# A four-layer selective-scan stack with attention behind it: other stage slots, another start order, a shorter last layer, and a residual sum made by TensorE

**Profile.** The page is one execution under the profiler, slowest core; times in us unless marked ns, Lnnn a source line. Parts: engine busy times, 40 slices in busy tenths (PEclk is TensorE's granted clock), DMA queues, the critical chain, the costliest instruction groups (busy, mean ns, idle before and its releaser), DMA issues. The chain is left out here.

```text
span 985.4 us, 11588 instructions
## 1 busy us (share of the span) xinstructions
PE 809.9 (82%) x3124; PEld 504.4 (51%) x3124; DVE 773.1 (78%) x1366; ACT 640.1 (65%) x1408; POOL 634.5 (64%) x558
## 2 busy tenths in 40 slices
PE   3687888977877888788778887867899999989978
PEld 1244545544544554455445553433566665558953
DVE  1179988989989889999898898996587877847723
ACT  2467868777878677778696786754566666635423
POOL 1069989989999989998899899997200000013300
PEclk9869999999999899989998999898899999999979
DMA  2557524416416324244162342500000000000000
GB/s 72 193 190 271 215 74 175 168 59 208 162 55 246 112 108 162 94 181 162 56 216 90 131 162 78 191 1 0 1 1 1 1 0 1 1 1 1 1 0 21
DMA packets 16082, 95.14 MB, mean 97 GB/s; under 512 B 3188, under 2 KB 5592, under 8 KB 7832
## 3 DMA queue, kind: packets, MB, share of 16 engines
q1 hardware_dynamic: 16024, 94.48, 26.9%
HBM read 93.30 MB, written 1.18 MB: 96 GB/s over the span
## 5 line engine op out<-in xcount | busy, mean ns | idle before, releaser
L1259 POOL TENSOR_TENSOR hc<-hs,bc 128x640 f32<-128x640 f32 x256 | 397.9, 1555 | 29.5 <-DVE hs L1118 26.9
L1343 PE MATMUL psum<-hc,ident 128*128 128x320 f32 x1024 | 331.5, 461 | 59.3 <-POOL hc L1259 59.1
L1343 PEld LDWEIGHTS psum<-hc,ident 128*128 128x128 f32 x1024 | 199.7, 201 | 179.1 <-POOL hc L1259 101.2
L1250 POOL TENSOR_TENSOR drive<-uu,bc 128x320 f32<-128x320 f32 x256 | 224.6, 878 | 39.4 <-DVE uu L1133 39.4
L1118 DVE TENSOR_TENSOR_SCAN hs<-psum,drive 128x320 f32<-128x320 f32 x256 | 209.0, 816 | 48.1 <-ACT psum L937 44.9
L1111 DVE TENSOR_TENSOR_SCAN hs<-drive,psum 128x320 f32<-128x320 f32 x256 | 205.7, 803 | 0.0
L937 ACT ACTIVATE psum<-dt,nega 128x320 f32<-128x320 f32 x256 | 133.6, 522 | 73.8 <-DVE hs L1118 72.5
L1301 PE MATMUL psum<-hn,wtap 128*128 128x320 f32 x256 | 98.2, 517 | 49.8 <-DVE xi L1151 45.0
L946 ACT ACTIVATE drive<-dt,nega 128x320 f32<-128x320 f32 x256 | 138.5, 547 | 0.0
L1128 DVE TENSOR_TENSOR psum<-psum,bc 128x320 f32<-128x320 f32 x256 | 122.4, 478 | 1.5
L384 POOL COPY dt<-hs 128x256 f32<-128x256 f32 (+1 forms) x8 | 3.1, 397 | 182.9 <-DVE hc L353 170.4
(11 more groups left out here) (148 smaller groups left out, 1163.3 us busy)
## 6 DMA issues: line engine op xcount, KB each, us to landing
bc<-x_scratch SPq DMA_DIRECT2D x64, 1280.0 KB, 6.4
wtap<-w_taps SPq DMA_DIRECT2D x4, 512.0 KB, 7.6
win<-w_in SPq DMA_DIRECT2D x4, 256.0 KB, 6.8
wq<-w_q SPq DMA_DIRECT2D x2, 512.0 KB, 8.9
wo<-w_o SPq DMA_DIRECT2D x2, 512.0 KB, 12.9
x_scratch<-xd SPq DMA_DIRECT2D x16, 40.0 KB, 1.5
h<-xT SPq DMA_DIRECT2D x1, 512.0 KB, 4.2
wout<-w_out SPq DMA_DIRECT2D x4, 128.0 KB, 5.9
```

The lines of the kernel that those rows point to most:

```text
L1250: pool.tensor_tensor(dbu1[:, s % NBUF, :], uu1[:, n % 2, :], row(n, s, 1), ALU.mult)\
L1259: pool.tensor_tensor(hc[:, s % NBUF], hs[:, s % NBUF], c_s, ALU.mult).then_inc(S["hc_ready"], 1)
L1343: i = mm(bank(Y_BANK + hf), ident[:, :], hc[:, s % NBUF, hf, :], start=False, stop=s == STATES - 1)
```

**Starting point.**

| what | value |
|---|---|
| median of three runs | 988.32 us (986.79 to 989.27) |
| the profiled execution | 987.34 us, span 985.4 us |
| busy: TensorE (PE) | 809.9 us, 82% |
| busy: VectorE (DVE) | 773.1 us, 78% |
| busy: ScalarE (ACT) | 640.1 us, 65% |
| busy: GpSimd (POOL) | 634.5 us, 64% |
| granted TensorE clock, mean | 0.944 |

**Reference program.**

```python
p = silu(ctx @ pre_w1) @ pre_w2
h = concatenate([p, x], axis=1)                 # 64 + 256 tokens
for l in range(4):
    h = h + mamba_block(rmsnorm(h, norm_w[l]), ...)
x = rmsnorm(h, final_norm_w)[:, 64:, :]

def mamba_block(x, ...):                        # INNER 256 channels, STATES 16
    xi, z = split(x @ ip_w.T)
    xi = silu(causal_conv4(xi) + cb)
    dt, Bm, Cm = split(xi @ xp_w.T)
    dt = softplus(dt @ dtp_w.T + dtp_b)
    # h_t = exp(dt*A) * h_(t-1) + dt*B*xi ;  y_t = sum over states of h_t * C_t
    y = scan(...) + xi * D
    return (y * silu(z)) @ op_w.T
```

**Patch.**

- The stages of `tail`, `head` and `gate_of` become functions of their own and get other slots: the multiply that gives half 0 of `xi` goes from slot 11 to slot 10 and half 1 from 15 to 14; the masked pick of the softplus from 10 to 11; the sigmoid of the convolution is made in one slot; the last factor of the gate moves into the next step.
- Ahead of the first scan, steps 0 and 1 are written out in another order: the two convolution halves of step 0 get a bank each, its z product goes ahead of the projected rows, and half 1 of step 1's convolution comes behind the first scan factors. The input loads are split over two semaphores, and the second layer's weights are loaded and scaled at the start.
- In the last layer, z, the gate, the product with C, the sum and the output projection leave out the 64 leading columns.
- The residual: TensorE adds `ident` times `h` into the output projection's bank, and ScalarE copies the bank to `h`; VectorE's add goes away.

The core of the diff (`first_col(T)` is the first column of the views named with `lo`):

```diff
+        def z_bank(n):
+            return Y_BANK if n == 0 else Q_STAGE
+        def conv_bank(n, hf):
+            return P_STAGE if n == 0 and hf else Q_STAGE
...
+        def first_col(T):
+            return PREP if T // BATCH == LAYERS - 1 else 0
...
-            for dst, src in ((ctx_sb[:, :], ctxT), (pw1[:, :], pre_w1), (pw2[:, :], pre_w2),
-                             (par[:, :, :], params.rearrange("l p k -> p l k")),
-                             (h[:, :, PREP:TOK], xT.rearrange("d (b t) -> d b t", b=BATCH)), (fn[:, :], fnorm)):
-                sp.dma_start(dst, src).then_inc(S["loads"], 16)
+            for dst, src in ((ctx_sb[:, :], ctxT), (pw1[:, :], pre_w1), (pw2[:, :], pre_w2)):
+                sp.dma_start(dst, src).then_inc(S["pre_loaded"], 16)
+            for dst, src in ((par[:, :, :], params.rearrange("l p k -> p l k")), (fn[:, :], fnorm),
+                             (h[:, :, PREP:TOK], xT.rearrange("d (b t) -> d b t", b=BATCH))):
+                sp.dma_start(dst, src).then_inc(S["x_loaded"], 16)
...
             load_in(0)
             load_pre(0)
             load_post(0)
+            load_in(1)
...
-                if T == -1:
-                    load_in(1)
...
+            def dt_abs(n):
+                act.wait_ge(S["dtp_ready"], n + 1)
+                wait(act, S["c3_ready"], n)
+                A(u[:, :, :], bank2(Q_STAGE), ACT.Abs).then_inc(S["abs_ready"], 1)
+                wait(act, S["rlc_ready"], n)
+                A(rl[:, :, :], bank2(Q_STAGE), ACT.Relu).then_inc(S["rl_ready"], 1)
...
+            def dt_poly(n):
+                act.wait_ge(S["sqr_ready"], n + 1)
+                if n == 0:
+                    act.wait_ge(S["row_ready"], n + 1)
+                elif live(n - 2):
+                    act.wait_ge(S["h_ready"], BATCH + n - 1)
+                else:
+                    act.wait_ge(S["hn_ready"], n + 2)
+                A(bank2(P_STAGE), c3[:, :, :], ACT.Copy, bias=13.0 / 16).then_inc(S["q_ready"], 1)
...
+            def residual(T):
+                b, lo = T % BATCH, first_col(T)
+                act.wait_ge(S["op_ready"], T + 1)
+                A(h[:, b, lo:], bank(R_STAGE, lo), ACT.Copy).then_inc(S["h_ready"], 1)
             def out_square(b):
...
+            square(0)
+            rstd_of(0)
+            square(1)
+            conv_exp(0, 0)
+            conv_sigmoid(0, 0)
+            conv_exp(0, 1)
+            conv_sigmoid(0, 1)
+            rstd_of(1)
+            z_copy(0)
+            rows_copy(0)
+            diagonal(0)
+            dt_abs(0)
+            dt_exp(0)
+            dt_square(0)
+            dt_poly(0)
+            dt_mask(0)
+            conv_exp(1, 0)
+            dt_log(0)
+            conv_sigmoid(1, 0)
+            dt_relu(0)
+            dt_copy(0)
+            da0_of(0, 0)
+            da0_of(0, 1)
+            da1_of(0, 0)
+            conv_exp(1, 1)
+            conv_sigmoid(1, 1)
+            for T in range(STEPS):
+                tail, head = live(T + 1), live(T + 2)
                 for s in range(STATES):
-                    if live(T):
+                    if T or s:
                         da1_of(T, s)
-                        if s + 2 < STATES:
-                            da0_of(T, s + 2)
-                    if live(T + 1) and s == STATES - 1:
+                    if s + 2 < STATES:
+                        da0_of(T, s + 2)
+                    elif s == STATES - 1 and tail:
                         da0_of(T + 1, 0)
                         da0_of(T + 1, 1)
-                    if live(T + 1):
-                        tail(s, T + 1)
-                    if live(T + 2):
-                        head(s, T + 2)
-                    if live(T):
-                        gate_of(s, T)
-                    if s == 2 and live(T + 1) and (T + 1) % BATCH == 0:
+                    if s == 0 and head:
+                        square(T + 2)
+                    if s == 1 and tail:
+                        rows_copy(T + 1)
+                        z_copy(T + 1)
+                    if s == 2 and T:
+                        gate_sigmoid(T - 1)
+                    if s == 2 and tail and (T + 1) % BATCH == 0:
                         diagonal((T + 1) // BATCH)
+                    if s == 3 and tail:
+                        dt_abs(T + 1)
+                    if s == 4 and head:
+                        rstd_of(T + 2)
+                    if s == 5 and tail:
+                        dt_exp(T + 1)
+                    if s == 5:
+                        gate_relu(T)
+                    if s == 6 and tail:
+                        dt_square(T + 1)
+                    if s == 6 and T:
+                        residual(T - 1)
+                    if s == 7 and tail:
+                        dt_poly(T + 1)
+                        dt_mask(T + 1)
+                    if s in (8, 12) and head:
+                        conv_exp(T + 2, s // 12)
+                    if s in (9, 13) and head:
+                        conv_sigmoid(T + 2, s // 13)
+                    if s == 10 and tail:
+                        dt_log(T + 1)
+                    if s == 10:
+                        gate_exp(T)
+                    if s == 11 and tail:
+                        dt_relu(T + 1)
+                    if s == 14 and tail:
+                        dt_copy(T + 1)
+                    if s == (15 if tail else 11):
+                        gate_log(T)
                     if T == STEPS - 1:
+                        if s == 13:
+                            gate_sigmoid(T)
                         last_step(s)
+            residual(STEPS - 1)
...
+            def norm_of(n):
+                l, b = n // BATCH, n % BATCH
+                V.wait_ge(S["rstd_ready"], n + 1)
+                wait(V, S["zp_ready"], n)
+                wait(V, S["convp_ready"], 2 * n)
...
-                V.tensor_tensor(y2[:, :, :], bank2(Y_BANK), ez[:, :, :], ALU.mult).then_inc(S["y2_ready"], 1)
-            def residual(T):
-                b = T % BATCH
-                V.wait_ge(S["op_ready"], T + 1)
-                V.tensor_tensor(h[:, b, :], h[:, b, :], bank(R_STAGE), ALU.add).then_inc(S["h_ready"], 1)
+                V.tensor_tensor(y2[:, :, lo:], bank2(Y_BANK, lo), ez[:, :, lo:], ALU.mult).then_inc(S["y2_ready"], 1)
...
+            norm_of(0)
+            xi_of(0, 0)
+            xi_of(0, 1)
+            norm_of(1)
+            poly_of(0)
+            pick(0)
+            dt_sum(0)
+            uu1_of(0)
+            xi_of(1, 0)
+            u0_of(0)
+            dbu0_of(0, 0)
+            for T in range(STEPS):
+                tail, head = live(T + 1), live(T + 2)
                 for s in range(STATES):
-                    if live(T):
-                        scan0(T, s)
-                    if s == 3 and live(T - 1):
+                    scan0(T, s)
+                    if s == 3 and T:
                         gate2(T - 1)
-                    if s == 13 and live(T + 1):
+                    if s == 13 and tail:
                         uu1_of(T + 1)
-                    if s < STATES - 1 and live(T):
+                    if s + 1 < STATES:
                         dbu0_of(T, s + 1)
-                    if s == STATES - 1 and live(T + 1):
+                    elif tail:
                         u0_of(T + 1)
                         dbu0_of(T + 1, 0)
-                    if live(T):
-                        scan1(T, s)
-                    if s == 2 and live(T - 1):
+                    scan1(T, s)
+                    if s == 0 and T == 0:
+                        xi_of(1, 1)
+                    if s == 2 and T:
                         gate1(T - 1)
-                    if s == 6 and live(T - 1):
-                        residual(T - 1)
-                    if live(T + 1):
-                        tail(s, T + 1)
-                    if live(T + 2):
-                        head(s, T + 2)
+                    if s == 5 and head:
+                        norm_of(T + 2)
+                    if s == 8 and tail:
+                        poly_of(T + 1)
+                    if s == 10 and head:
+                        xi_of(T + 2, 0)
+                    if s == 11 and tail:
+                        pick(T + 1)
+                    if s == 12 and tail:
+                        dt_sum(T + 1)
+                    if s == 14 and head:
+                        xi_of(T + 2, 1)
...
+                lo = first_col(T)
                 pool.wait_ge(S["scan0_done"], idx + 1)
                 pool.wait_ge(S["scan1_done"], idx + 1)
                 wait(pool, S["y_step"], idx - NBUF + 1)
-                c_s = row(T, s, 0).rearrange("p (o t) -> p o t", o=1).broadcast_to([128, HALVES, TOK])
-                pool.tensor_tensor(hc[:, s % NBUF], hs[:, s % NBUF], c_s, ALU.mult).then_inc(S["hc_ready"], 1)
-            for T in range(-2, STEPS):
+                c_s = row(T, s, 0)[:, lo:].rearrange("p (o t) -> p o t", o=1).broadcast_to([128, HALVES, TOK - lo])
```

(230 more changed lines are left out.)

125 lines of the change are left out of this document (15 added, 110 removed).

**Predicted.** GpSimd and VectorE nearly tie at 38.9 us a step; with xi earlier, GpSimd's floor decides. Savings of 18 (first twelve steps), 8 (next three), 8 (end) and 11 us (start) sum to 45, giving 944 us, range 928 to 964.

**Effect.** The kernel now needs 4.2% less time.

The changed kernel takes 948.0 us (median of four runs, 941.55 to 949.88) against 988.64 us (four runs of the kernel before): a ratio of 0.958, 95% interval 0.953 to 0.963. The forecast was 944 us, with a range of 928 to 964. The profiled execution took 946.24 us, span 944.4 us.

What follows compares the result with a forecast made beforehand.

Steps and rivals of the forecast that it cites:

- this chain: Slot 12: ScalarE waits 4.68 us for the second convolution half, which waits for half 0 of xi; most of that stall goes.
- Then GpSimd's floor decides: First twelve steps: with VectorE under 36.5 us, GpSimd's floor near 37 us sets the step; 37.4 us taken, 18 us less.
- VectorE's lost add: Each step: VectorE's residual add, 0.47 us in the timeline, goes away, helping VectorE need under 36.5 us.
- ScalarE's wait for TensorE: Slot 6: the residual makes ScalarE wait; if scan factors are held over 6 us each step, about 995 us; slower 0.04.
- 14 us ahead of the first scan: Before the first scan: four terms give about 14 us, some 3 come back in the first slots, leaving 11 us.
- loads 2: Ahead of the first scan: the split loads save 2 us.
- the convolution half 3: Ahead of the first scan: convolution half 1 without its wait for xi saves 3 us.
- z 2: Ahead of the first scan: the earlier z saves 2 us.
- dt's copy 3.8: Ahead of the first scan: dt's copy no longer stands behind the 3.80 us convolution wait.
- The last layer: First three steps: product with C shrinks by a fifth, 5 us a step; VectorE binds near 36 us, giving 8 us.
- The last step and the stretch behind its scans: Last step falls to about 33 us, the 5.6 us behind the last scan to about 3: 8 us in all.

**Why the prediction was right, and which step of it failed.**

The kernel took 948.0 us where 944 was forecast (988.6 before; ratio 0.958, interval 0.953 to 0.963).

**The main cause is one operation made one slot earlier.** TensorE cannot begin the second half of the convolution before VectorE has made half 0 of `xi`. Before the change that came late: in the steps 1 to 11 TensorE waited 30.6 us for `xi` ahead of the convolution (10.7 after the change). ScalarE stood in slot 12 waiting for that half (46.8 us in the eleven steps, 0.2 after the change), the scan factors behind it in its program came late, and VectorE waited in slot 13, 2.4 us in each of the steps 1 to 11 (26.9 us in eleven). The forecast read this chain from the waits, and the runs confirm it from both sides. With this one operation moved in the old kernel, and nothing else, the time fell from 988.0 to 963.9 us, more than half of the whole gain, and the eleven steps from 39.4 to 38.0 us each. With it, the masked pick and its logarithm put back in the new kernel, the time rose from 948.0 to 991.1 us and the steps from 37.9 to 41.0 us. So these three in their late slots cost the new kernel more than they cost the old one (39.4 us a step); part of that are other waits, in slots 9 and 10, since the old order inside slot 9 was not restored, and what `xi` alone costs there no run shows.

**"Then GpSimd's floor decides" failed as a reason, though its number was close.** The forecast put GpSimd's floor at 37 us a step, said that VectorE would need under 36.5 us, and took 37.4 us; measured were 37.9. GpSimd was indeed at its floor, a little higher than forecast: busy 414.6 us in eleven steps, 37.7 a step, and idle 2.3 us in front of its larger product. But with that product (the product with C) shortened by a fifth, 4.7 us less a step, the steps took 38.2 us and the kernel 947.6 us, no less than 948.0. TensorE's granted clock was lower there (0.91 over the steps, not 0.97), which may have hidden some of the relief; but with the residual back on VectorE, where the clock was alike (0.94 and 0.95), the same cut brought the steps only from 37.9 to 37.6 us. So other waits hold VectorE at nearly the same height, and it does not come under 36.5 us: it is busy 35.6 us a step (391.6 in eleven) and waited another 2.3 in the changed kernel. The traces show two such waits. ScalarE waits about 2 us a step for the first half of the convolution (14.3 us in eleven steps before, 19.8 after, 21.5 with both changes), and VectorE behind it; no run took this wait away, so that it sets the step is argued. ScalarE's wait for the output projection grew to 11.9 us when GpSimd's work was cut, and with it gone the kernel fell from 947.6 to 941.1 us. What makes TensorE late with the first half, its order of work in slots 4 to 8 or its clock, was not separated by a run.

**The residual was worth nothing in this kernel.** The forecast counted VectorE's lost add, 0.47 us a step, toward the gain, and feared ScalarE's wait for TensorE as the way to a slower kernel. That wait was 4.6 us in eleven steps, not 6 us in each. With the add back on VectorE the kernel took 945.4 us (ratio 0.956, interval 0.953 to 0.959): no difference that can be measured either way. Only with GpSimd's product cut as well did the wait cost something, as said above.

**The start came out as forecast, in part by luck.** Forecast were 14 us ahead of the first scan, 3 of them given back; the traces show 15.0 and 2.3. But the four terms that the forecast named (loads 2, the convolution half 3, z 2, dt's copy 3.8) add up to 10.8 us, not 14. From the start to step 0's first convolution 2.2 us fell away (16.40 to 14.15: the first product starts 3.9 us earlier, but the convolution then waits for GpSimd's scaling of its weights), from there to the projected rows 4.8 (14.9 to 10.1), from the rows to dt's product 3.3 (5.6 to 2.4), and from there to dt's copy 4.4 (18.0 to 13.5). By these stretches the loads were sized right and the other three too small. The 2.3 us come back in step 0, where the second half of step 1's convolution is now made: VectorE waits 3.4 us for it in the first slots.

**The last layer was mis-sized in its first three steps.** Forecast were 8 us, from a base of 38.9 us a step; measured were 4.4. The average did not fit that stretch: step 14, which has no norm and convolution of a later step to make, took only 35.2 us before, and 34.6 after. Step 12 took 38.9 us after the change: VectorE waited 3.1 us in it, although GpSimd's product was already the short one. The last step and the stretch behind its scans gave 3.4 and 4.0 us, where 8 together were forecast; of the 4.0, about 2 us lie within what the stretch varied by between runs of the old kernel. Shortening the product with C in the old kernel, in every layer, gave 0.5% in all (983.0 us, ratio 0.995): 2.7 us in the last step (35.8 to 33.1) and nothing in the steps 1 to 14. Without the earlier `xi` that trim is worth little, and with it, as said above, it did not shorten the steps 1 to 11 either. The other trims and the new start were not run alone; their shares are read from the stretches of the two traces.

The terms thus come to 12.7 us for the start with step 0 (11 forecast), 16.5 in the steps 1 to 11 (18, for the steps 0 to 11), 4.4 in the next three (8), and 3.4 and 4.0 at the end (8 together): 41.0 us between the two spans, where 45 were forecast.

**What to carry to other kernels.**

Where engines run in program order, a short operation in a late slot can hold three engines: follow the wait back to the operation that another engine needs first, and move that one forward before giving anybody less work. When a wait is removed, look for the next limit among all the engines and their waits, not only at the busiest one: here GpSimd was 99% busy in the eleven steps, and taking 4.7 us a step from it gained nothing that could be measured, because waits through TensorE and ScalarE held VectorE at nearly the same height. A stretch's own steps, not the kernel's average step, are the base for what a trim there can give.

**What the runs showed of the hardware.**

A wait of TensorE cost more than its length. In the kernel with the slots put back, TensorE stood idle for 4.16 us ahead of the second convolution half; the granted clock was 0.73 over that stretch and 0.50 (1.2 of 2.4 GHz) in the 4.4 us behind it, where four matmul records of the convolution took 2.50 us. In the changed kernel the gap ahead of the same work was 0.87 us, the clock stayed at 1.00, and the same four took 1.34 us. So the late `xi` lengthened the convolution that waited for it as well. The Trainium skill says in "TensorE: Matmul & The Clock Gate" (What's actually happening) that the array's clock is gated between these two levels by how busy TensorE has been; the trace agrees, with the numbers above. Over the steps 1 to 11 the mean granted clock was 0.94 before, 0.97 in the changed kernel, 0.92 with the slots put back and 0.91 with GpSimd's product shortened in the changed kernel.
